# One scaling instead of two norms at the front of a state-space stage, and a feed-forward product that reads both factors from PSUM

### What does this kernel compute?

```python
x = L0_attn_x                                        # (1, 4096, 256), float32
x = x + 0.5 * ffn(_layernorm(x), ...)                # mixture of experts, stage a
x = x + attn(_layernorm(x), ...)                     # state-space stage b: the change is here
x = x + 0.5 * ffn(_layernorm(x), ...)                # mixture of experts, stage c

def attn(x, ...):                                    # x is the layer norm's output, eps 1e-5
    residual = x
    h = rmsnorm(x, norm1_w)                          # eps 1e-6
    z = einsum('bld,ed->ble', h, in_proj_w)
    z = z * sigmoid(einsum('bld,ed->ble', h, gate_proj_w))
    ssm_out = selective_scan(z, ...)                 # 512 channels x 16 states over 4096 steps
    x = residual + einsum('ble,de->bld', ssm_out, out_proj_w)
    hn = rmsnorm(x, ffn_norm_w)
    ff = einsum('blh,dh->bld', silu(einsum('bld,hd->blh', hn, ffn_gate_w))
                               * einsum('bld,hd->blh', hn, ffn_up_w), ffn_down_w)
    return x + ff
```

### What does the change do?

The feed-forward's up product is no longer copied from PSUM to `ff` by ScalarE. VectorE multiplies the sigmoid (`eB`) by the gate product in PSUM into `ff`, and then `ff` by the up product in PSUM. At the front, one scale computed from the variance, (v(1 + 1e-6) + 1e-11) to the power -1/2, gives the twice-normed rows straight from `xf`; the squares, the mean square, the second power and the row scaling of the front are gone. The residual `yln` is now made by ScalarE from `hrow`, with a ratio that GpSimd computes in two small products; before, VectorE made it from `xf`. The semaphores follow.

```diff
@@ -720,8 +720,7 @@
 
 
 AT = {
-    "statistics": 0, "variance": 1, "pow": 2, "layernorm": 3, "front_squares": 4, "front_mean": 7, "front_rms": 7,
-    "front_row": 9, "front_turn": 14, "hT": 14, "gate": (16, 20, 24, 29), "in": (18, 22, 26, 31),
+    "statistics": 0, "variance": 1, "pow": 2, "layernorm": 3, "ratio": 4, "front_turn": 14, "hT": 14, "gate": (16, 20, 24, 29), "in": (18, 22, 26, 31),
     "gate_exp": (18, 22, 26, 31), "gate_ln": (19, 23, 27, 32), "gate_sigmoid": (20, 24, 28, 33),
     "z": (21, 25, 29, 32), "residual": 20, "C": 37, "C_copy": 39, "B": 33, "B_copy": 35,
     "dt": (35, 37, 40, 42, 45, 48, 50, 53), "dt_exp": (39, 44, 50, 55), "dt_log": (40, 46, 51, 56),
@@ -729,8 +728,8 @@
     "sum_turn": (5, 6, 7, 8), "ssm": (10, 11, 12, 13), "out": (14, 15, 16, 17), "xa": (18, 20),
     "back_squares": (21, 21), "base": (18, 20), "back_mean": 21, "back_rms": 21, "back_row": 24, "back_turn": 25,
     "hnT": 27, "ffn_gate_product": (29, 34, 39, 44, 49, 54), "ffn_up_product": (29, 36, 41, 46, 51, 56),
-    "ffn_exp": (31, 36, 41, 46, 51, 56), "ffn_up_copy": (32, 37, 42, 47, 52, 57), "ffn_ln": (32, 37, 42, 47, 52, 57),
-    "ffn_sigmoid": (33, 38, 43, 48, 53, 58), "ffn_gate": (33, 38, 43, 48, 53, 58),
+    "ffn_exp": (31, 36, 41, 46, 51, 56), "ffn_ln": (32, 37, 42, 47, 52, 57),
+    "ffn_sigmoid": (32, 37, 42, 47, 52, 57), "ffn_gate": (33, 38, 43, 48, 53, 58),
     "ffn_product": (34, 39, 44, 49, 54, 59), "down": (60, 61, 62, 63, 64, 65, 66, 67), "x2": (65, 69),
 }
 END = max(AT["x2"]) + 1 - UNITS
@@ -798,13 +797,14 @@
         negA = sb("negA", [P, EB * N])
         stats = sb("stats", [P, CT, 6])
         mv = sb("mv", [P, CT, 2])
-        ve = sb("ve", [P, CT])
-        rstd = sb("rstd", [P, CT])
+        ve = sb("ve", [P, 2, CT])
+        rstd = sb("rstd", [P, 2, CT])
+        ratio = sb("ratio", [P, CT])
         sq = sb("sq", [P, D])
-        ssq = sb("ssq", [P, 2, CT])
-        ms = sb("ms", [P, 2, CT])
-        rr = sb("rr", [P, 2, CT])
-        nhalf = sb("nhalf", [P, CT])
+        ssq = sb("ssq", [P, CT])
+        ms = sb("ms", [P, CT])
+        rr = sb("rr", [P, CT])
+        nhalf = sb("nhalf", [P, 2, CT])
 
         pH = [pb(f"pH{i}") for i in range(HT_BANKS)]
         pF = [pb(f"pF{i}") for i in range(2)]
...
@@ -900,14 +900,6 @@
 
             u0 = u % UNITS
             return u0 // EB, u0 % EB, q if 0 <= u < UNITS else 1 - q, c * UNITS + u
-
-        def squares_before(side, c):
-
-            if side == 0:
-                backs = max(c - 2, 0) if isinstance(c, int) else c - 2
-                return (backs + c) * CT
-            fronts = min(c + 3, CHUNKS) if isinstance(c, int) else c + 3
-            return (fronts + c) * CT
 
         def softplus(eng, g, u, c, q):
 
@@ -958,14 +950,14 @@
                             load(xb[:, :, :], c - 1, s_bld)
                     if n == 6 and xf_load:
 
-                        sp.wait_ge(s_y, CT * (c + 2))
+                        sp.wait_ge(s_ln, CT * (c + 2))
                         load(xf[:, :, :], c + 2, s_fld)
                     if n == 11 and front:
                         store_B(c + 1)
             load(xf[:, :, :], 0, s_fld)
             for name in FFN_WEIGHTS:
                 sp.dma_start(w[name][:], ffn[name]).then_inc(s_ffn, 16)
-            sp.wait_ge(s_y, CT)
+            sp.wait_ge(s_ln, CT)
             load(xf[:, :, :], 1, s_fld)
             store_B(0)
             chunk(0, False, False, True, True)
@@ -981,20 +973,20 @@
         @block.gpsimd
         def _(pool):
             g = nc.gpsimd
-            g.memset(nhalf[:, :], -0.5).then_inc(s_init, 1)
+            g.memset(nhalf[:, :, :], -0.5).then_inc(s_init, 1)
             g.memset(state[:, :, :], 0.0).then_inc(s_init, 1)
             pool.wait_ge(s_init, 2)
 
-            def rms(side, c):
-                pool.wait_ge(s_ms[side], c + 1)
-                g.tensor_tensor(rr[:, side, :], ms[:, side, :], nhalf[:, :], ALU.pow).then_inc(s_rr[side], 1)
-
             def front(u, c, q):
                 if u == AT["pow"]:
-                    pool.wait_ge(s_ve, c + 1)
-                    g.tensor_tensor(rstd[:, :], ve[:, :], nhalf[:, :], ALU.pow).then_inc(s_rstd, 1)
-                if u == AT["front_rms"]:
-                    rms(0, c)
+                    pool.wait_ge(s_ve, 2 * (c + 1))
+                    g.tensor_tensor(rstd[:, :, :], ve[:, :, :], nhalf[:, :, :], ALU.pow).then_inc(s_rstd, 1)
+                if u == AT["ratio"]:
+                    pool.wait_ge(s_rstd, c + 1)
+                    wait(pool, s_y, CT * c)
+                    g.tensor_tensor(ratio[:, :], ve[:, 1, :], rstd[:, 1, :], ALU.mult).then_inc(s_scaled, 1)
+                    pool.wait_ge(s_scaled, c + 1)
+                    g.tensor_tensor(ratio[:, :], ratio[:, :], rstd[:, 0, :], ALU.mult).then_inc(s_ratio, 1)
 
             def back(u, c, q):
                 for i in range(2):
@@ -1004,7 +996,8 @@
                         pool.wait_ge(s_bld, 16 * (c + 1))
                         g.tensor_tensor(xb[:, 2 * i:2 * i + 2, :], xb[:, 2 * i:2 * i + 2, :], xa[:, 2 * i:2 * i + 2, :], ALU.add).then_inc(s_base, 1)
                 if u == AT["back_rms"]:
-                    rms(1, c)
+                    pool.wait_ge(s_ms, c + 1)
+                    g.tensor_tensor(rr[:, :], ms[:, :], nhalf[:, 0, :], ALU.pow).then_inc(s_rr, 1)
 
             def input_of_scan(u, c, q):
 
@@ -1046,21 +1039,14 @@
             a.activation(negA[:, :], negA[:, :], ACT.Copy, scale=-1.0).then_inc(s_neg, 1)
             act.wait_ge(s_neg, 2)
 
-            def squares(side, rows, before, tiles):
-
-                for t in tiles:
-
-                    wait(act, s_sq, before + t)
-                    a.activation(sq[:, :], rows[:, t, :], ACT.Square, accum_out=ssq[:, side, t:t + 1]).then_inc(s_sq, 1)
-
             def front(u, c, q, alone=False):
-                if u == AT["front_squares"]:
-                    act.wait_ge(s_ln, CT * (c + 1))
-                    squares(0, hrow, squares_before(0, c), range(CT))
-                if u == AT["front_row"]:
-                    act.wait_ge(s_rr[0], c + 1)
+                if u == AT["residual"]:
+
+                    if not isinstance(c, int) or c > 1:
+                        act.wait_ge(s_xa, 2 * (c - 1))
+                    act.wait_ge(s_ratio, c + 1)
                     for t in range(CT):
-                        a.activation(hrow[:, t, :], hrow[:, t, :], ACT.Copy, scale=rr[:, 0, t:t + 1]).then_inc(s_hrow, 1)
+                        a.activation(yln[:, q, t, :], hrow[:, t, :], ACT.Copy, scale=ratio[:, t:t + 1]).then_inc(s_y, 1)
                 if u == AT["hT"]:
                     for d in range(DC):
                         act.wait_ge(s_fullF[d], c * F_USES[d] + 1)
@@ -1109,12 +1095,15 @@
                 for i in range(2):
                     if u == AT["back_squares"][i]:
                         act.wait_ge(s_xa, 2 * c + i + 1)
-                        squares(1, xa, squares_before(1, c), range(2 * i, 2 * i + 2))
+                        for t in range(2 * i, 2 * i + 2):
+
+                            wait(act, s_sq, c * CT + t)
+                            a.activation(sq[:, :], xa[:, t, :], ACT.Square, accum_out=ssq[:, t:t + 1]).then_inc(s_sq, 1)
                 if u == AT["back_row"]:
-                    act.wait_ge(s_rr[1], c + 1)
+                    act.wait_ge(s_rr, c + 1)
                     act.wait_ge(s_base, 2 * (c + 1))
                     for t in range(CT):
-                        a.activation(xa[:, t, :], xa[:, t, :], ACT.Copy, scale=rr[:, 1, t:t + 1]).then_inc(s_hn, 1)
+                        a.activation(xa[:, t, :], xa[:, t, :], ACT.Copy, scale=rr[:, t:t + 1]).then_inc(s_hn, 1)
                 if u == AT["hnT"]:
                     for d in range(DC):
                         act.wait_ge(s_fullK[d], c * K_USES + 2)
@@ -1125,12 +1114,8 @@
                     if u == AT["ffn_exp"][b]:
                         act.wait_ge(s_fullK[0], c * K_USES + 3 + b)
 
-                        wait(act, s_ff, c * FB + b)
+                        wait(act, s_gu, c * FB + b)
                         a.activation(eB[0:m, :], back_bank(0, b, alone)[0:m, :], ACT.Exp, scale=-1.0).then_inc(s_eB, 1)
-                    if u == AT["ffn_up_copy"][b]:
-
-                        act.wait_ge(s_fullK[1], c * K_USES + 3 + b)
-                        a.activation(ff[0:m, b, :], back_bank(1, b, alone)[0:m, :], ACT.Copy).then_inc(s_up, 1)
                     if u == AT["ffn_ln"][b]:
                         act.wait_ge(s_eB, c * FB + b + 1)
                         a.activation(eB[0:m, :], eB[0:m, :], ACT.Ln, bias=1.0).then_inc(s_lnB, 1)
@@ -1182,7 +1167,7 @@
 
             def front(u, c, q, alone=False):
                 if u == AT["front_turn"]:
-                    pe.wait_ge(s_hrow, CT * (c + 1))
+                    pe.wait_ge(s_ln, CT * (c + 1))
 
                     wait(pe, s_C, c)
                     wait(pe, s_ea0, EB * c)
@@ -1264,9 +1249,7 @@
```

(53 more changed lines are left out.)

### What did one profiled run look like?

How to read it: one execution, slowest core, us unless ns; L and a number is a source line. 1 busy time by engine, 2 the same in 40 slices (tenths; PEclk the granted TensorE clock), 3 DMA queues, 4 the chain that set the end, 5 groups by cost and what they waited for, 6 DMA issues and landing times. The chain is left out here.

```text
span 2646.8 us, 31365 instructions
## 1 busy us (share of the span) xinstructions
PE 2235.7 (84%) x8348; PEld 1341.2 (51%) x8349; DVE 1514.4 (57%) x2238; ACT 925.9 (35%) x1727; POOL 1328.7 (50%) x1086
## 2 busy tenths in 40 slices
PE   7999999996575777878778787777686999999998
PEld 3565666664243435445454544445353555666665
DVE  5212222222499999898998989899934312222222
ACT  3111222111445564545556455464422111221121
POOL 1722444442268576665767667576501631444443
PEclk9999999998777898988989888898798999999999
DMA  5323222223011101111110111101005232222222
GB/s 186 121 77 109 46 44 44 45 44 68 25 41 40 36 25 52 29 45 33 30 53 25 44 37 44 29 24 49 24 16 188 81 116 61 45 44 44 46 46 34
DMA packets 94342, 144.74 MB, mean 55 GB/s; under 512 B 13808, under 2 KB 69808, under 8 KB 91792
## 3 DMA queue, kind: packets, MB, share of 16 engines
q1 hardware_dynamic: 62800, 105.87, 12.2%
q0 software_dynamic: 31424, 37.53, 8.8%
HBM read 102.70 MB, written 40.65 MB: 54 GB/s over the span
## 5 line engine op out<-in xcount | busy, mean ns | idle before, releaser
L1018 POOL TENSOR_TENSOR b_dB<-b_dtz,b_Bn 128x512 f32<-128x512 f32 x512 | 672.6, 1319 | 399.3 <-DVE b_h L1410 341.2
L1410 DVE TENSOR_TENSOR_SCAN b_h<-b_dA,b_state,b_dB 128x512 f32<-128x512 f32 x512 | 650.2, 1270 | 24.4 <-ACT b_dA L1147 18.3
L1180 PE MATMUL b_pH<-const,b_h 128*128 128x128 f32 x2048 | 371.8, 315 | 313.4 <-DVE b_acc L1425 267.4
L1180 PEld LDWEIGHTS b_pH<-const,b_h 128*128 128x128 f32 x2048 | 269.8, 160 | 504.7 <-issue 220.5
L1147 ACT ACTIVATE b_dA<-b_dt,b_negA 128x512 f32<-128x512 f32 x512 | 351.3, 687 | 344.0 <-DVE b_h L1410 341.0
L1425 DVE SCALAR_TENSOR_TENSOR b_acc<-b_pH,b_C,b_acc 128x512 f32<-128x512 f32 x480 | 349.8, 729 | 23.6 <-PE b_pH L1180 23.2
L320 POOL DMA_INDIRECT out<-c_ys,c_slot_ids x71 | 112.4, 1583 | 153.8 <-DVE c_ys L692 139.8
L320 POOL DMA_INDIRECT x<-a_ys,a_slot_ids x71 | 112.5, 1585 | 153.4 <-DVE a_ys L692 141.8
L661 DVE TENSOR_TENSOR a_hs<-a_sg,a_pU 128x512 f32<-128x512 f32 x71 | 48.8, 688 | 236.6 <-PE a_pU L455 236.6
L661 DVE TENSOR_TENSOR c_hs<-c_sg,c_pU 128x512 f32<-128x512 f32 x71 | 48.8, 688 | 236.5 <-PE c_pU L455 236.5
L312 POOL DMA_INDIRECT c_xs<-normed_c,c_slot_ids x71 | 69.5, 979 | 153.4 <-PE c_pX L446 152.2
(11 more groups left out here) (293 smaller groups left out, 3543.4 us busy)
## 6 DMA issues: line engine op xcount, KB each, us to landing
b_Bn<-b_rows SPq DMA_DIRECT2D x128, 256.0 KB, 3.3
Wa<-moe SPq DMA_DIRECT2D x9, 1536.0 KB, 7.4
Wc<-moe SPq DMA_DIRECT2D x9, 1536.0 KB, 7.4
a_x_all<-x SPq DMA_DIRECT2D x8, 512.0 KB, 8.7
normed_a<-a_xnb SPq DMA_DIRECT2D x8, 512.0 KB, 2.9
x<-a_ys SPq DMA_DIRECT2D x16, 256.0 KB, 2.1
b_xf<-x SPq DMA_DIRECT2D x8, 512.0 KB, 3.8
b_xb<-x SPq DMA_DIRECT2D x8, 512.0 KB, 4.0
```

The source lines that it names most:

```text
L1018: g.tensor_tensor(dB[:, u % B_BUFS, :], dtz[:, q, k, :], Bn[:, n % 2, :], ALU.mult).then_inc(s_dB, 1)
L1180: last = t_.transpose(bank[:, i * P:(i + 1) * P], part, ident)
L1410: v_.tensor_tensor_scan(h[:, n % H_BUFS, k, :], dA[u % A_BANKS][:, :], dB[:, u % B_BUFS, :], initial=state[:, n, k:k + 1], op0=ALU.mult, o ...
```

### What were the times without the change?

| | |
|---|---|
| median of 3 runs (lowest, highest) | 2647.62 us (2647.51, 2652.22) |
| the profiled execution, its span | 2648.62 us, 2646.8 us |
| granted TensorE clock, mean | 0.918 |
| busy share PE, DVE, ACT, POOL, whole span | 84%, 57%, 35%, 50% |
| stage b: front of chunk 0 / chunks with scans / back of chunk 7 | from 654.77 / about 707 to 1930 / to 1995 us |
| 1000 to 1400 us: busy PE, DVE, ACT, POOL | 309, 365, 210, 257 of 400 us, clock 0.88 |
| VectorE scan, weighted sum | 1270 ns, 729 ns |
| ScalarE: four row scalings, four squares with their reads | 1.70 us, 2.1 us |
| ScalarE: sigmoid's last pass, decay | 0.62 us, 0.69 us (starts about 0.52 and 0.6 behind each other) |

### What happened to the run time?

Change in run time: -1.7%.

The kernel after takes 2607.21 us (median of 6 runs, 2602.68 to 2611.7) against 2650.14 us for the kernel before beside it: a ratio of 0.9828, 95% interval 0.9813 to 0.9843. The profiled execution has a span of 2608.7 us and a mean granted clock of 0.919.

A forecast was written before the change was run, and what follows sets the result against it. VectorE was taken to set the pace in the state-space stage, with PE, ACT and POOL mostly waiting. Terms -29 - 5 + 4 - 3 - 5 - 1 - 1 = -40 us gave 2608 us, range 2592 to 2630.

The forecast's parts named there:

- The feed-forward term: State-space stage: dropping ScalarE's up copy returns about three quarters of VectorE's 38.4 us wait, -29 us; rest reappears in pH.
- The second product: Feed-forward on VectorE: reading PSUM beside SBUF, like the form at 682 ns instead of 819 ns, gives -5 us.
- The residual: Moved off VectorE, hardly gains: idling for squares costs +0.6 us in each of six chunks, +4 in all; chunk 0 -3.
- The last chunk: End of the state-space stage: the residual's forecast names six chunks and chunk 0, with no term for this one.
- The serial front: Ahead of the first chunk, layer norm's start to the transposes: of 7.0 us, 1.4 stay, -5 us.
- The two small terms: Removed small mean squares give -1 us; the last product of the tail gives -1 us.
- The way to a slower kernel: PE-bound feed-forward slots return all 38.4 us as pH waits, squares hold VectorE longer: near 2655 us; slower 0.02.

### Why the prediction came out near the time, and which terms were off

**The main cause, shown.** The kernel gained because VectorE no longer waits for ScalarE's copy of the up product. That wait was 38.4 us over the scans, and it is gone. With the feed-forward part alone the kernel took 2607.0 us, the same as with the whole change (2607.2 us) and some 43 to 46 us under the kernel before. With the norms and the residual alone it took 2646.9 us, 6 us under.

**Why there was such a wait, shown.** ScalarE works in order. It stood at the copy until TensorE had made the up product, and VectorE's next operand came from the copy. The waits of ScalarE in the kernel before, 705 to 1930 us:

```profile
ACT b_ff L1133 <- PE b_pK L1271: 92.3, 36, 3.9
```

With the copy put back unread ahead of the sigmoid, stage b of a single run was 84.5 us longer than after; at one such copy ScalarE idled 3.13 us and VectorE 3.62 us. Behind the sigmoid the same copy, with the second product held until it was done, made stage b 9.9 us longer. So the copies' own work, 48 of about 0.6 us, is the smaller part. The Trainium skill (PSUM — Partial Sum Buffer, Engine vs sequencer instructions) calls the queues of ScalarE, VectorE and GpSimd strictly first in, first out; the order of these rows agrees.

**The feed-forward term, predicted -29 and -5, too small.** The prediction let a quarter of the 38.4 us come back as waits for TensorE's transposes, and that step was mis-sized. With the feed-forward part alone 6.1 us came back (2.3 for the transposes in `pH`, 3.8 for the product that `b_C` is copied from), in the whole change 8.6 us (4.8 and 3.8). Stage b lost 39.6 us where 34 were forecast for this part.

**The second product, predicted -5, right.** Its operands were two tiles in SBUF and are now one in SBUF and one in PSUM, and its mean fell from 819 to 659 ns. Before, its median was 666 ns and its longest 1724 ns; after, 655 and 687 ns. So a few long executions vanished: 11 of 48 took 840 ns or more. The Trainium skill (SBUF — State Buffer, Who interferes with whom) says that a VectorE instruction with two SBUF inputs contends with a GpSimd instruction that reads SBUF, and one with a single SBUF input outside the two-port modes does not. By that rule the 1724 ns would be a wait for a GpSimd product, and the rows agree: each of the five executions of 1572 ns or more began while GpSimd's product `b_dtz` was running and ended 0.55 us behind it. Part of the gain moved: the subtraction on `b_eo`, which has two SBUF inputs, rose from 775 to 874 ns, 3.2 us over its 32 executions. In all, VectorE's busy time fell by 5.6 us with the feed-forward part alone.

**The residual, predicted to gain hardly anything: right in kind, its price not sized alone.** The prediction said that ScalarE's four rows would stand between the second xa and the squares, so that VectorE would idle for the mean square. It does: 3.15 us in each of six chunks, and the mean square starts 5.00 us after xa ended, 4.54 before (+0.46; 0.6 was said). The price of six chunks was put at 4 us. Put on the kernel before, the norms and the residual together made them 4.1 us longer; put on the kernel with the feed-forward part, 4.6 us. These two differences hold the norms' gain in the chunks too, so the residual by itself costs more. With the rows back on VectorE and all else unchanged, the six chunks took 7.7 us less: 3.2 us are the 18.9 us of waits for the squares less the 15.7 us of work that they replaced, and 4.5 us are longer waits for the transposes, which the prediction did not count. Chunk 0 took 4.0 us more (3 was said), of which 1.8 us are one wait for the transposes. These are single traces, and the medians, 2609.0 and 2607.2 us, don't separate the two kernels.

**The last chunk, put at nothing.** With the residual on VectorE, the last chunk and its back took 204.3 us, and 204.2 us with the feed-forward part alone; with the whole change they took 207.1 us. TensorE was busy 156.5 us there instead of 151.2, at a granted clock of 0.84 against 0.87. Why the clock differs is open.

**The serial front, predicted -5, measured -3.8.** From the layer norm's start to the transposes lie 1.5 us instead of 7.0 us. Two things took 1.3 us back. The power of eight columns instead of four took 1.67 us instead of 1.05 us. And the first matmuls behind the transposes ran slower: the first two groups of four took 3.78 and 2.22 us where they had taken 3.43 and 1.88 us, at a granted clock of 0.50 and 0.85 where it had been 0.57 and 1.00. So the lower of the two levels, 1.2 GHz, held longer into them. The first scan's wait for its input, 1.82 us instead of 1.52, is another 0.3 us.

**The two small terms, predicted -1 each.** The mean squares went from 16 executions (2.6 us) to 8 (1.6 us). In the last back, from the mean square to the last `b_xb`, 43.15 us lie instead of 43.55 us, a gain of 0.4.

**Why the sum was still near.** -40 us were forecast, stage b lost 38.8 us. The feed-forward was underrated by 6 us, and the norms and the residual overrated by about as much: forecast at -5, they add nothing on top of the feed-forward part (stage b 1299.9 us without them, 1300.8 us with them). Two misses of opposite sign cancelled, and that was luck. The way to a slower kernel, TensorE handing the whole wait back, did not occur.

### What carries over to other kernels?

An instruction placed on an in-order engine costs what it waits for, paid by whatever stands behind it. Before moving work to an idle engine, ask when its input comes and which operand of the pace setter queues behind it: here the same four rows cost 12 us more in slot 20 than in slot 22 (2607.2 and 2595.4 us), and an unread copy cost 84.5 or 9.9 us of stage b by its place. Work taken off the busiest engine is worth nothing if that engine then waits for the engine that took it. The residual rows, 20 us of VectorE's work, were such work in slot 20; in slot 22, behind what VectorE waits for, moving them was worth 13.6 us against the same kernel with the rows on VectorE.

### What did the hardware show that was not expected?

GpSimd's power on a tiny tile takes longer with more columns: 128x4 took 1022 ns and 128x8 took 1646 ns, while the product of 128x4 took 253 ns. The groups of GpSimd, after, 705 to 1930 us:

```profile
L983 POOL TENSOR_TENSOR b_rstd<-b_ve,b_nhalf 128x8 f32<-128x8 f32 x7 | 11.5, 1646 | 2.9 <-DVE b_ve L1323 2.8
L1000 POOL TENSOR_TENSOR b_rr<-b_ms,b_nhalf 128x4 f32<-128x4 f32 x8 | 8.2, 1022 | 16.2 <-DVE b_ms L1364 16.0
L987 POOL TENSOR_TENSOR b_ratio<-b_ve,b_rstd 128x4 f32<-128x4 f32 x7 | 1.8, 253 | 0.0
```
